# The last edge stage: harmonics times vector components on ScalarE instead of VectorE

### What is the reference?

```python
up0 = h0 @ W_up0
up1 = jnp.einsum('ncx,cd->ndx', h1, W_up1)
r = silu(edge_rbf @ M1); r = silu(r @ M2); r = silu(r @ M3)
tpw = (r @ M4).reshape(-1, 4, C)
x0, x1 = up0[snd], up1[snd]
sh0, sh1 = edge_sh[:, 0], edge_sh[:, 1:]
m0e = tpw[:, 0] * x0 * sh0[:, None] + tpw[:, 3] * jnp.einsum('ecx,ex->ec', x1, sh1) * inv3
m1e = tpw[:, 1][:, :, None] * x0[:, :, None] * sh1[:, None, :] + tpw[:, 2][:, :, None] * x1 * sh0[:, None, None]
msg0 = segment_sum(m0e, rcv); msg1 = segment_sum(m1e, rcv)
```

### What does the change do?

ScalarE makes `by_sh`: for each of the four tiles and three components one activation of 64 columns that copies with a per-partition scale, ahead of `by_sh0`. VectorE's single multiplication of 768 columns falls away. The two sums of the dot product move from VectorE's front part (one group ahead) to the beginning of the products of the same group. TensorE's part stays as it was.

```diff
-        pe_f, act_f = ..., Stages(sem("act"), ["r0", "r1", "r2", "by_sh0"])
+        pe_f, act_f = ..., Stages(sem("act"), ["r0", "r1", "r2", "by_sh", "by_sh0"])
-        dve_f = Stages(sem("dve_front"), ["hot", "by_sh", "dot2", "dot"])
-        dve_b = Stages(sem("dve_back"), ["tp0", "tp3", "x0_part", "tp2", "tp1", "m1"])
+        dve_f = Stages(sem("dve_front"), ["hot"])
+        dve_b = Stages(sem("dve_back"), ["dot2", "dot", "tp0", "tp3", "x0_part", "tp2", "tp1", "m1"])
...
                 act.wait_ge(dve_b.sem, dve_b.at("m1", k - 2))
                 settle(act)
                 for j in range(J):
+                    for t in range(3):
+                        ins = nc.scalar.activation(by_sh[b % 2][:, j, t, :], rows[b][:, j, (t + 1) * C3:(t + 2) * C3], ACT.Copy, scale=sh[b][:, j, t + 1:t + 2])
+                ins.then_inc(act_f.sem, 1)
+                for j in range(J):
                     ins = nc.scalar.activation(by_sh0[b % 2][:, j, :, :]..., rows[b][:, j, :], ACT.Copy, scale=sh[b][:, j, 0:1])
                 ins.then_inc(act_f.sem, 1)
...
-                dve.wait_ge(gathered[b], 16 * J * (i + 1))
-                x = rows[b][:, :, :].rearrange("p j (t c) -> p j t c", t=4)
-                link("by_sh", nc.vector.tensor_tensor(by_sh[b % 2][:, :, :, :], x[:, :, 1:4, :], sh[b][:, :, 1:4].unsqueeze(3).broadcast_to([P, J, 3, C3]), ALU.mult))
-                link("dot2", ...)
-                nc.vector.tensor_tensor(dot[b % 2][:, :, :], dot[b % 2][:, :, :], by_sh[b % 2][:, :, 2, :], ALU.add).then_inc(dve_f.sem, 1)
...
-                dve.wait_ge(dve_f.sem, dve_f.at("dot", k))
+                dve.wait_ge(act_f.sem, act_f.at("by_sh", k))
+                link("dot2", nc.vector.tensor_tensor(dot[b % 2][:, :, :], by_sh[b % 2][:, :, 0, :], by_sh[b % 2][:, :, 1, :], ALU.add))
+                link("dot", nc.vector.tensor_tensor(dot[b % 2][:, :, :], dot[b % 2][:, :, :], by_sh[b % 2][:, :, 2, :], ALU.add))
                 dve.wait_ge(act_f.sem, act_f.at("by_sh0", k))
```

More of the change, by code:

```diff
@@ L1673, in edge_messages @@
         gathered = [m.dma_sem(f"e3_gathered{b}") for b in range(NB)]
-        pe_f, act_f = Stages(sem("mlp"), ["z0", "z1", "z2", "tp"]), Stages(sem("act"), ["r0", "r1", "r2", "by_sh0"])
+        pe_f, act_f = Stages(sem("mlp"), ["z0", "z1", "z2", "tp"]), Stages(sem("act"), ["r0", "r1", "r2", "by_sh", "by_sh0"])
         pe_b = Stages(sem("sums"), ["sum"])
-        dve_f = Stages(sem("dve_front"), ["hot", "by_sh", "dot2", "dot"])
-        dve_b = Stages(sem("dve_back"), ["tp0", "tp3", "x0_part", "tp2", "tp1", "m1"])
+        dve_f = Stages(sem("dve_front"), ["hot"])
+        dve_b = Stages(sem("dve_back"), ["dot2", "dot", "tp0", "tp3", "x0_part", "tp2", "tp1", "m1"])
         merges = Stages(sem("merges"), ["merged"])
@@ L1794, in front @@
                                         dst_c[b][:, :].unsqueeze(2).broadcast_to([P, J, P]), ALU.is_equal).then_inc(dve_f.sem, 1)
-                dve.wait_ge(gathered[b], 16 * J * (i + 1))
-                x = rows[b][:, :, :].rearrange("p j (t c) -> p j t c", t=4)
-                link("by_sh", nc.vector.tensor_tensor(by_sh[b % 2][:, :, :, :], x[:, :, 1:4, :], sh[b][:, :, 1:4].unsqueeze(3).broadcast_to([P, J, 3, C3]), ALU.mult))
-                link("dot2", nc.vector.tensor_tensor(dot[b % 2][:, :, :], by_sh[b % 2][:, :, 0, :], by_sh[b % 2][:, :, 1, :], ALU.add))
-                nc.vector.tensor_tensor(dot[b % 2][:, :, :], dot[b % 2][:, :, :], by_sh[b % 2][:, :, 2, :], ALU.add).then_inc(dve_f.sem, 1)
             def products(k, i, b):
```

### Where does the old version spend its time?

The page is one execution under the profiler, slowest core; times in us unless marked ns, Lnnn a source line. Parts: engine busy times, 40 slices in busy tenths (PEclk is TensorE's granted clock), DMA queues, the critical chain, the costliest instruction groups (busy, mean ns, idle before and its releaser), DMA issues. The chain is left out here.

```text
span 7225.1 us, 107786 instructions
## 1 busy us (share of the span) xinstructions
PE 5055.8 (70%) x17655; PEld 3193.7 (44%) x17656; DVE 4456.3 (62%) x9901; ACT 2411.9 (33%) x6345; POOL 3422.9 (47%) x3323
## 2 busy tenths in 40 slices
PE   6875856665555777758866666757655678888864
PEld 4764744433332222223555444334433445555553
DVE  5563542222228999987337666359978458888834
ACT  0321310001116888865336652201100123333310
POOL 0027737767735555537347770047760045555500
PEclk9999998886668999989878888778978779999965
DMA  0221334440005666655248894158882122222200
GB/s 27 81 65 33 82 95 130 130 106 13 25 19 153 170 172 171 170 141 136 67 87 143 140 133 94 41 156 244 244 216 72 37 59 72 71 72 73 73 12 18
DMA packets 706237, 730.33 MB, mean 101 GB/s; under 512 B 393824, under 2 KB 528154, under 8 KB 705923
## 3 DMA queue, kind: packets, MB, share of 16 engines
q0 software_dynamic: 174976, 448.25, 25.4%
q1 hardware_dynamic: 461319, 267.68, 14.0%
q10 hardware_dynamic: 69888, 13.86, 0.9%
HBM read 630.03 MB, written 95.25 MB: 100 GB/s over the span
## 5 line engine op out<-in xcount | busy, mean ns | idle before, releaser
L845 POOL DMA_INDIRECT a_rows<-source,a_pair x1476 | 1498.8, 1015 | 803.1 <-issue 327.9
L870 PE MATMUL a_sums<-a_rows,ident 128*128 128x256 f32 (+1 forms) x2832 | 1050.9, 518 | 49.0 <-DVE a_rows L970 46.6
L862 PE MATMUL a_near<-own,a_hot_t 128*128 x726 | 335.8, 547 | 699.2 <-DVE a_hot_t L918 698.8
L870 PEld LDWEIGHTS a_sums<-a_rows,ident 128*128 128x128 f32 x2832 | 613.7, 223 | 474.4 <-issue 169.9
L1713 POOL DMA_INDIRECT e_rows<-table_up,e_idx x532 | 591.1, 1111 | 462.6 <-DMA e_rbf<-in_rbf_t 315.8
L900 ACT ACTIVATE a_rows<-a_rows,a_power 128x128 f32<-128x128 f32 (+1 forms) x2420 | 785.3, 409 | 7.8
L926 DVE TENSOR_TENSOR a_mixed<-a_rows,a_near 128x1024 f32<-128x1024 f32 (+1 forms) x360 | 567.9, 1578 | 192.1 <-DMA a_rows<-source,a_pair 178.3
L688 POOL DMA_INDIRECT by_dst_slots<-by_dst_pairs,by_dst_place x440 | 468.6, 1065 | 166.0 <-issue 140.0
L862 PEld LDWEIGHTS a_near<-own,a_hot_t 128*128 128x128 f32 x726 | 120.2, 206 | 903.3 <-issue 901.7
L401 PE MATMUL e_sums<-e_rows,e_hot 128*128 x1056 | 366.7, 500 | 213.0 <-POOLq L377 196.6
L688 POOL DMA_INDIRECT by_row_slots<-by_row_pairs,by_row_place x416 | 416.8, 1002 | 137.4 <-issue 136.0
(11 more groups left out here) (510 smaller groups left out, 10104.3 us busy)
## 6 DMA issues: line engine op xcount, KB each, us to landing
a1v_part<-parts SPq DMA_DIRECT2D x125, 256.0 KB, 2.6
parts<-a_part SPq DMA_DIRECT2D x120, 256.0 KB
parts<-a_part SPq DMA_DIRECT2D x234, 128.0 KB
sd_key_r<-by_dst_key_cols SPq DMA_DIRECT2D x110, 256.0 KB, 3.2
sr_key_r<-by_row_key_cols SPq DMA_DIRECT2D x104, 256.0 KB, 3.3
a_rows<-source,a_pair POOLq DMA_INDIRECT x1476, 4.8
a_near_r<-by_dst_near_f SPq DMA_DIRECT2D x252, 64.0 KB, 5.3
a2v_part<-parts SPq DMA_DIRECT2D x125, 128.0 KB, 2.1
```

Source lines behind the costliest of these rows:

```text
L845: pool.indirect_dma_start(out=rows[b][:, j, :], out_offset=None, in_=table, in_offset=bass.IndirectOffsetOnAxis(ap=pair[b][:, j, 1:2], axi ...
L862: nc.tensor.matmul(near[b % 2][:, 0:W], hot_t[b % 2][:, 0, :], own[:, bass.ds(w, 1), :].rearrange("p a c -> p (a c)"), start=True, stop=False)
L870: nc.tensor.matmul(sums[b % 2][:, 0:W], m.ident[:, :], rows[b][:, j, V0:V0 + W], start=(j == 0), stop=(j == J - 1)).then_inc(pe_s.sem, 1)
```

### What were the times without the change?

| | |
|---|---|
| median of 3 runs | 7237.0 us |
| the profiled execution | 7226.95 us, its span 7225.1 us |
| busy TensorE, VectorE, ScalarE, GpSimd | 70%, 62%, 33%, 47% of the span |
| VectorE's multiplication by the harmonics, first and last start | 5852.0 and 6892.3 us |
| the stretch 6200 to 6400 us: TensorE, VectorE, ScalarE, GpSimd busy | 175.59, 163.82, 69.70, 112.36 us of 200 us |
| the same stretch: granted clock of TensorE | 0.92 |

### Faster or slower?

Run time stayed within half a per cent, down by 0.4%.

The changed kernel takes 7206.67 us (median of 6 runs, 7197.33 to 7218.56) against 7236.17 us of the kernel before beside it: a ratio of 0.996 with a 95% interval of 0.9949 to 0.997, 29.5 us less. The forecast was 7202 us.

The account below looks back on a forecast made before the run. ScalarE was to become the limit of the last edge stage; a round of 28.9 + 1.3 to 2.0 = 30.2 to 30.9 us saves 23 to 46 us over 33 rounds: 7202 us, between 7155 and 7255 us.

Parts of the forecast that it names:

- The price of the new work: ScalarE, last edge stage: twelve 64-wide activations per group at an estimated 0.24 us each, 2.9 us per group.
- The forecast's case for a slower kernel: 64-wide activation costs 0.293 us like a 128-wide one; round grows 2.6 us, kernel ends at 7287 us; chance of slower 0.20.
- ScalarE becomes the limit at today's step: Last edge stage: ScalarE's step of 2.47 + 0.29 + 2.87 + 1.60 = 7.23 us, near VectorE's 7.22 us, so steps don't shorten.
- The gain lies at the round's end: New work fills ScalarE's idle time at the round's end, leaving 1.3 to 2.0 us; a round 0.7 to 1.4 us shorter.

### Why was the prediction right, and what it left out?

The main cause is that VectorE, which set the step of 7.2 us (one group of 512 edges), lost its multiplication, and that ScalarE took over as the limit with almost the same step, so that only the end of each round of four groups became shorter. A round fell from 31.57 us in most cases to 30.08 or 30.57 us, and the last edge stage with its 33 rounds by 32.2 us. With eight of ScalarE's twelve new activations per group left out the stage fell by a further 42.6 us. With four more per group, 0.96 us of work, the steps that ScalarE sets grew by 0.66 to 0.95 us and the last step of the round, where it had stood idle, by nothing (at the full clock of TensorE; the stage grew by 115.5 us, in part by a lower clock).

**The price of the new work: right.** Twelve 64-wide activations were estimated at 0.24 us each from the spacing of 128- and 256-wide ones. They take 2.97 us with one at 334 ns, (2.97 - 0.334) / 11 = 0.240 us apart. The forecast's case for a slower kernel, that a 64-wide activation takes the 0.293 us of a 128-wide one, fell with this. The Trainium skill, page "ScalarE: Activation LUTs", section "What ACT_TABLE_LOAD costs", gives 186 ns plus 0.833 ns per column, 93 ns for a pointer operand and an overlap of 93 ns; worked out for 64 columns and one pointer this is an estimate of 332 ns and 239 ns apart, and the trace agrees.

**ScalarE becomes the limit at today's step: right.** The forecast step was 7.23 us. Two of the four steps of a round at the full clock last 7.20 and 7.24 us, and ScalarE's first SiLU, the activation behind the first product of the small network on the edges, follows the last scaled copy of the step before without idle time.

**The gain lies at the round's end: right in its sum, and in part by luck.** ScalarE was to keep 1.3 to 2.0 us idle there, its idle time before less the new work. It keeps 0.86 us, as the end of the round goes another way now: before, TensorE's last sums waited 0.86 us for VectorE's message; after, they follow ScalarE's third SiLU and the product behind it without idle time on TensorE. Four steps of 7.23 us and 0.86 us make 29.78 us, which is what a round at the full clock took when VectorE's wait for the second of the moved sums was set one instruction later. Losses that the sum did not hold raise this: the wait to 30.08 us at the full clock, TensorE's clock to 30.57 and 33.4 us in the other rounds. So a round at the full clock lies below the forecast 30.2 to 30.9 us, and that the mean round of 30.66 us lies inside is luck.

**The moved sums had no price: missed.** The prediction counted the multiplication that leaves VectorE and not that its two sums now stand right ahead of the products, with a wait on the second sum and three more behind it. With the sums moved alone the kernel before became 0.38% slower (stage +24.0 us). The whole account of the stage, by runs, is 1056.3 us before; 1080.3 us with the sums moved; 981.5 us with the multiplication off VectorE and a third of it on ScalarE; 1024.1 us with all of it there: +24.0 - 98.8 + 42.6 = -32.2 us. The loss hardly shows in the changed kernel because ScalarE's limit covers most of it: with the wait set one instruction later there a round at the full clock fell from 30.08 to 29.78 us, most rounds stayed at 30.56 us, and the stage took 1025.9 us, with four rounds of the low clock in place of three.

**TensorE's clock had no price: missed.** Three rounds of 32 at a granted clock of 0.85 last 33.4 us, since ScalarE waits for the small network's matmuls there (up to 3.33 us). They cost about 3 x 3 = 9 us. The 18 rounds at 0.94 are 0.5 us longer than those at the full clock, another 9 us. Before the change six rounds at 0.84 cost 6 x 0.5 = 3 us.

**The step that VectorE was expected to keep was off.** After the loss of the multiplication it was taken, ahead of the run with a third of ScalarE's new work, as 7.22 - 0.95 = 6.27 us; there it measured 6.60 us, and 0.29 us of the difference is the wait on the second sum. So VectorE stands only 0.6 us behind ScalarE, and relieving ScalarE further gives half of what was expected (a typical round of 29.1 us in place of 28).

What stays open: why rounds at the full clock alternate with those at 0.94, and why the run with four more activations had the full clock in only 4 rounds of 32. No run was made on that.

### What carries over to other kernels?

Before work is moved to an engine that looks idle, add up that engine's own chain in one step, its waits for others included: here ScalarE was busy 22 us of a 30 us round and yet set it, and of the 3.8 us that four small instructions more per step added to its work in a round, 2.57 us lengthened the round at an equal clock. Compare rounds of the same granted clock before a difference is put down to the work: the mean over the stage had said 3.5 us. Look also at what a move does to the order of waits on the engine that is relieved: moving two sums ahead of four waits cost 24 us in the stage, and the same move with the wait set one instruction later gained 19 us there without any work leaving VectorE.

### What did the runs show of the hardware that was not expected?

On VectorE a wait for the result of the instruction just issued costs 0.12 us when it stands alone (0.99 us against 0.87 us from start to start) and 0.32 us when three more waits stand behind it (0.66 us against 0.34 us). With an independent instruction between the two it is hidden: the three other waits stand behind the sum in the 0.34 us as well. The Trainium skill, page "VectorE: DVE Perf Modes", section "The DRAIN you can't avoid", reports the same time for eight copies with a semaphore after each and with one at the end. In the runs here VectorE also waits on the semaphore of its own last instruction, and there the time differs, by the 0.12 and 0.32 us above.

TensorE's granted clock fell to 0.50, the 1.2 GHz level, from 6394 to 6402 us in one round of the changed kernel, behind a stretch of single small products with 0.56 us idle before each. The same stretch begins the round at 6300 us, which kept the full clock, so the cause isn't shown. Before the change such a round was only 0.5 us longer than its neighbours, as VectorE set the pace; after it, TensorE's products stand in ScalarE's chain, and the round is about 3 us longer.
